# The last normalisation of a fused two-layer program is done inside the banded attention's last head group

## What was changed

- `window_stage`, last head group: after a tile's sum, DVE also aggregates its statistics, POOL takes the root tile by tile, DVE normalises the tile into `xn_all`, PE turns it, ACT and DVE write its high and low parts, POOL adds it to a running sum of tokens. The last three tiles are turned into the banks of the projection.
- For steps 2 to 5 of the first group `add_y` is moved ahead of the output's normalisation, and `normalise` of later pairs ahead of the mask.
- The stage n2 is gone. Its loads are issued at the start of `tail_stage`, in another order: router, task tables, shared weights, constant tables, then the 8 MB of expert weights. The split of the router's weights and the mean are done there too; the Gelu that warmed ACT's table is gone.
- The logits' high and low weights stand side by side in one matmul of 128 columns; `fold` adds the halves when the logits are turned.
- The experts' down weights (4 MB) are loaded later and in 7 parts, the 24 scalings of the identity come after the last row group on ACT.

```diff
@@ window_stage, PE
+            def turn_out(t):
+                pe.wait_ge(normed, NT + t + 1)
+                if t < NT - 3:
+                    pe.wait_ge(y_add, LAST + t + 3)
+                else:
+                    pe.wait_ge(u_read, 2 * N)
+                pe.wait_ge(x_lo, NT // 2 + (t if t < NT - 1 else t - 1))
+                for k in range(KD):
+                    last = nc.tensor.transpose(out_turned(t)[:, k * P:(k + 1) * P], out_n[:, t, k * P:(k + 1) * P], ident)
                 last.then_inc(turned, 1)
...
+                if n >= LAST + 4:
+                    turn_out(n - LAST - 4)
+            turn_out(NT - 3)
             out_project(N - 1)
+            turn_out(NT - 2)
+            turn_out(NT - 1)
@@ window_stage, ACT
+                if n >= LAST + 4:
+                    x_high_out(n - LAST - 4)
@@ window_stage, DVE
+            def normalise_out(t):
+                dve.wait_ge(rs, NT // 4 + t + 1)
+                nc.vector.tensor_scalar(out_n[:, t, 0:D], X[:, t, :], meanvar[:, t, 0:1], rstd[:, 1, t:t + 1],
+                                        ALU.subtract, ALU.mult).then_inc(normed, 1)
...
             for n in range(N + 1):
+                if n + EARLY_PAIRS < NT // 2:
+                    normalise(n + EARLY_PAIRS)
                 if n < N:
                     mask_max(n)
+                if 2 <= n < FILLING:
+                    add_y(n - 2)
...
-                if n >= 2:
+                if n >= LAST + 3:
+                    normalise_out(n - LAST - 3)
+                if n >= FILLING:
                     add_y(n - 2)
...
+                if n >= LAST + 4:
+                    x_low_out(n - LAST - 4)
+            normalise_out(NT - 2)
+            x_low_out(NT - 3)
             add_y(N - 1)
+            normalise_out(NT - 1)
+            x_low_out(NT - 2)
+            x_low_out(NT - 1)
@@ tail_stage, SP
+            sp.dma_start(wr[:], A["Wr"]...).then_inc(wr_in, 16)
+            sp.dma_start(w1[:], A["te_W1"]...).then_inc(te_in, 16)
...
+            for j in range(3):
+                sp.dma_start(raw[:, j, :], A["sW"][j, :, :]).then_inc(raw_in, 16)
...
-            sp.wait_ge(p_u, UNITS - GP)
-            for q in range(4):
-                down_weights(q * B * T, (q + 1) * B * T - TC)
+            early, late = 9 * GP * D, 14 * GP * D
+            sp.wait_ge(gated, NT * TOPK)
+            sp.wait_ge(p_u, UNITS - 2)
+            down_weights(early, (early + late) // 2)
+            down_weights((early + late) // 2, late)
             sp.wait_ge(p_u, UNITS)
...
             sp.wait_ge(lo, UNITS)
-            down_weights(4 * B * T + 2 * GP * D, 4 * B * T + 3 * GP * D)
-            down_weights(4 * B * T + 5 * GP * D, E_ * D)
+            down_weights(2 * GP * D, 3 * GP * D)
+            down_weights(5 * GP * D, early)
+            down_weights(late, E_ * D)
@@ tail_stage, PE
-                    for j, (w, x) in enumerate(passes((wr_hi, wr_lo), (xh, xl))):
-                        last = nc.tensor.matmul(ps_lT[:, i % 2, :], w[:, k, :], x[:, k, i * 512:(i + 1) * 512],
+                    nc.tensor.matmul(ps_lT[:, i % 2, :], wr_both[:, k, :], xh[:, k, i * 512:(i + 1) * 512],
+                                     start=(k == 0), stop=(k == KD - 1))
+                for k in range(KD):
+                    last = nc.tensor.matmul(ps_lT[0:E_, i % 2, :], wr_both[:, k, 0:E_], xl[:, k, i * 512:(i + 1) * 512],
...
+            logits(0)
+            pe.wait_ge(mean_out, 1)
+            pe.wait_ge(te_in, 96)
@@ program
-        norm_stage(nc, "n2", X, stats, ident, xh, xl, preload=(preload_route, 16 * 15),
-                   split=(wr[:], wr_hi[:], wr_lo[:]), keep=xn, mean=(ones, xmean, warm[:]))
```

More of the change, by code:

```diff
@@ L97, in rstd_of, with norm_stage @@
         nc.gpsimd.tensor_tensor(rstd[:, 1, tiles], rstd[:, 0, tiles], minus_half[:], ALU.pow).then_inc(rs, 1)
-def norm_stage(nc, tag, X, stats, ident, xh, xl, load=None, preload=None, split=None, keep=None, mean=None):
+def norm_stage(nc, tag, X, stats, ident, xh, xl, load=None, preload=None, split=None):
     with ExitStack() as ctx:
@@ L193, in _ @@
                 last.then_inc(turned, 1)
[L194 to L200, removed]
         @block.scalar
         def _(act):
-            if mean is not None:
-                nc.scalar.activation(warm, ident[0:1, 0:1], ACT.Gelu)
             for t in range(NT):
@@ L1403, in _ @@
                     high_wo(g + 1)
+            x_high_out(NT - 3)
+            x_high_out(NT - 2)
+            x_high_out(NT - 1)
+        FILLING = 6
         @block.vector
@@ L1541, in root, with root_out, sum_out @@
                 nc.gpsimd.tensor_tensor(rstd[:, 1, tiles], rstd[:, 0, tiles], minus_half[:], ALU.pow).then_inc(rs, 1)
+            def root_out(t):
+                pool.wait_ge(aggr, NT + t + 1)
+                nc.gpsimd.tensor_scalar(rstd[:, 0, t:t + 1], meanvar[:, t, 1:2], EPS, None, ALU.add).then_inc(eps_added, 1)
+                pool.wait_ge(eps_added, NT // 4 + t + 1)
+                nc.gpsimd.tensor_tensor(rstd[:, 1, t:t + 1], rstd[:, 0, t:t + 1], minus_half[:, 0:1], ALU.pow)\
+                    .then_inc(rs, 1)
+            def sum_out(t):
+                b = t // CH
+                pool.wait_ge(normed, NT + t + 1)
+                if t % CH == 0:
+                    nc.gpsimd.tensor_copy(acc[:, b, :], out_n[:, t, 0:D]).then_inc(summed, 1)
+                else:
+                    pool.wait_ge(summed, t)
+                    nc.gpsimd.tensor_tensor(acc[:, b, :], acc[:, b, :], out_n[:, t, 0:D], ALU.add).then_inc(summed, 1)
             nc.gpsimd.memset(minus_half[:], -0.5).then_inc(const, 1)
@@ L1569, in _ @@
                     combine(n + AHEAD)
+                if n >= LAST + 2:
+                    root_out(n - LAST - 2)
+                if n >= LAST + 3:
+                    sum_out(n - LAST - 3)
+            root_out(NT - 2)
+            sum_out(NT - 3)
+            root_out(NT - 1)
+            sum_out(NT - 2)
+            sum_out(NT - 1)
 AHEAD = 5
@@ L1587, with tail_stage @@
 XW = D + 8
-def tail_stage(nc, X, ident, tri, ones, own, wgu, xn, xmean, wr_split, small, planes, shared_w, spots, over_planes, A, xs, ys,
-               out):
+YR = 3
+HOMES = 2 * YR
+def tail_stage(nc, X, ident, tri, ones, wgu, xn, acc, small, planes, shared_w, rows, spots, before, A, xs, ys, out):
     with ExitStack() as ctx:
@@ L1597, in tail_stage @@
         sem = semaphores(nc, ctx, "t")
-        w1, b1, w2, b2, aff, rbias, cum, steps, number = small
-        wr_hi, wr_lo = wr_split
+        wr, w1, b1, w2, b2, aff, rbias, cum, steps, number = small
         xh, xl = planes
         s_hi, s_lo, raw = shared_w
-        place, gates, ids, total, share = spots
+        place, gates, ids, total, share, own, above, order, dest = spots
+        xT, m_th, m_hg, m_h, hT, yb = rows
         UNITS = NTC * GP
-        XR, YR = 4, 3
-        HOMES = 2 * YR
+        XR = 4
         NL = T // 512
@@ L1633, in tail_stage @@
             chosen = chosen_pad[:, PAD:PAD + NT, :]
[L1634 to L1643, removed]
+        before.close()
+        with ExitStack() as down_weights_room:
+            wd = sb("wd", [F_, E_ * D], F32, down_weights_room)
         xb = xn[:].rearrange("p (r j) d -> p r j d", j=4)
         turned_tiles = (1, 4, 7, 10, 13, 15)
-        diag = sb("diag", [P, len(turned_tiles), TOPK, P])
+        with ExitStack() as wd_room:
+            diag = sb("diag", [P, len(turned_tiles), TOPK, P], F32, wd_room)
         got = wgu[:].rearrange("p (t n) -> p t n", t=NT)
         ps = ctx.enter_context(nc.psum_tensor("t_ps", [P, 8, 512], F32))
-        ps_lT, ps_l, ps_r, ps_1, ps_e = ps[0:E_, 0:2, :], ps[:, 2:4, :], ps[:, 4:6, :], ps[:, 6, :], ps[:, 7, :]
+        ps_lT, ps_l, ps_r, ps_1, ps_e = ps[:, 0:2, :], ps[:, 2:4, :], ps[:, 4:6, :], ps[:, 6, :], ps[:, 7, :]
         ps_2, ps_3, ps_d = ps_1, ps_1, ps_1
@@ L1670, in tail_stage @@
             sem(n) for n in ("logits_read", "place_out", "ids_out", "sent", "held"))
+        wr_in, te_in, tables_in, raw_in, p_mean, mean_out = (
+            sem(n) for n in ("wr_in", "te_in", "tables_in", "raw_in", "p_mean", "mean_out"))
         p_g, p_u, p_down, e_th_out, e_hg_out, e_h_out, hi, lo, y_add, gated, shared_out = (
@@ L1698, in _ @@
         def _(sp):
+            sp.dma_start(wr[:], A["Wr"].rearrange("(k p) e -> p k e", p=P)).then_inc(wr_in, 16)
+            sp.dma_start(w1[:], A["te_W1"].rearrange("(k p) e -> p k e", p=P)).then_inc(te_in, 16)
+            sp.dma_start(b1[:], A["te_b1"].rearrange("(p a) -> p a", a=1)).then_inc(te_in, 16)
+            sp.dma_start(w2[:], A["te_W2"]).then_inc(te_in, 16)
+            sp.dma_start(b2[:], A["te_b2"].unsqueeze(0).broadcast_to([B, ND])).then_inc(te_in, 16)
+            sp.dma_start(aff[:], A["affinity"]).then_inc(te_in, 16)
+            sp.dma_start(rbias[:], A["router_bias"].unsqueeze(0).broadcast_to([P, E_])).then_inc(te_in, 16)
+            for j in range(3):
```

(110 more changed lines are left out.)

102 lines of the change are left out of this document (43 added, 59 removed).

## The computation

```python
x = x + _L1_attn_ref(_layernorm(x), ...)      # 16 heads of 128, window of 64 tokens
x = x + _L1_ffn_ref(_layernorm(x), ...)
# _L1_ffn_ref, on the normalised tokens `flat`:
xm = x.mean(axis=1)                            # mean over the 1024 tokens of each half
h1 = gelu(xm @ te_W1.T + te_b1); task_dist = softmax(h1 @ te_W2.T + te_b2)
logits = flat @ Wr.T + 0.5 * (task_dist @ affinity.T)
_, topk_idx = top_k(logits + router_bias, 4)   # 4 of 64 experts for each token
out = routed experts (64 wide each) + two shared experts on every token
```

## The kernel as it stood

| what | us |
| --- | --- |
| median of 3 runs (lowest, highest) | 2049.63 (2048.43, 2057.21) |
| profiled execution, its own time | 2056.59 |
| its span in the profile | 2054.8 |
| PE busy of 40 us, 1522 to 1562 (last five steps of the attention) | 28.24 |
| PE busy of 90 us, 1410 to 1500 (steps before them) | 90.00 |
| granted PE clock, share of full, 1560 to 1575 and 1575 to 1590 | 0.65 and 0.50 |
| first and last of 12 small loads issued in the norm stage | 1562.57 and 1567.84 |
| first matmul of the tail stage | 1585.97 |
| place of the first half's rows known (`place`, DVE L2099) | 1612.32 |
| last scatter to the experts (POOL L1754) | 1694.76 |
| 24 scalings of the identity for the end (ACT L2018), first and last | 1753.8 and 1760.5 |
| last copy of a row group on ACT; its fetches of odd tiles issued | 2016.45; 2022.30 |

### One profiled run, no edit

How to read it: one execution, slowest core, us unless ns; L and a number is a source line. 1 busy time by engine, 2 the same in 40 slices (tenths; PEclk the granted TensorE clock), 3 DMA queues, 4 the chain that set the end, 5 groups by cost and what they waited for, 6 DMA issues and landing times. The chain is left out here.

```text
span 2054.8 us, 39422 instructions
## 1 busy us (share of the span) xinstructions
PE 1791.8 (87%) x14440; PEld 1516.7 (74%) x14441; DVE 1303.9 (63%) x2649; ACT 803.4 (39%) x1962; POOL 780.5 (38%) x1037
## 2 busy tenths in 40 slices
PE   5999999999999999974899999999997618687784
PEld 3888888888888888862688888888876516576673
DVE  5877787777777788867666666666654506333334
ACT  3444444444444444423355555555552202322220
POOL 3333433343333444336524334333221570245551
PEclk9999999999999999985999999999997758888886
DMA  2100010002930000001100101000002421644426
GB/s 91 47 0 0 1 47 0 0 0 102 285 10 0 1 1 0 0 0 67 42 2 4 40 2 42 2 1 2 1 2 80 180 107 35 175 138 135 147 99 227
DMA packets 73551, 108.77 MB, mean 53 GB/s; under 512 B 25132, under 2 KB 53996, under 8 KB 72716
## 3 DMA queue, kind: packets, MB, share of 16 engines
q1 hardware_dynamic: 63100, 77.52, 13.1%
q0 software_dynamic: 9168, 25.31, 3.4%
q10 hardware_dynamic: 1152, 4.19, 0.5%
HBM read 62.30 MB, written 44.96 MB: 52 GB/s over the span
## 5 line engine op out<-in xcount | busy, mean ns | idle before, releaser
L1762 POOL DMA_INDIRECT ys<-t_yb,t_dest x127 | 121.8, 959 | 203.3 <-ACT t_yb L2012 170.9
L856 POOL TENSOR_TENSOR a_ms<-a_ms,a_esq 128x4 f32<-128x4 f32 x64 | 14.2, 222 | 444.8 <-DVE a_ms L750 444.8
L1353 ACT ACTIVATE b_prob<-b_sc,b_nmax 128x128 f32<-128x128 f32 x256 | 99.8, 391 | 137.4 <-DVE b_nmax L1442 137.4
L1437 DVE SCALAR_TENSOR_TENSOR b_sc<-b_ps_s,window_mask 128x512 f32<-128x512 f32 x64 | 44.3, 692 | 134.4 <-PE b_ps_s L1232 134.4
L1922 PE MATMUL t_ps<-t_wd,t_hT 64*128 x256 | 79.5, 462 | 45.6 <-ACT t_hT L2005 24.4
L1206 PE MATMUL b_ps_u<-xh,b_w_hi 128*128 128x512 f32 x256 | 113.1, 442 | 3.4 <-DVE b_rope L1429 2.4
L619 DVE RECIPROCAL a_rz<-a_ps_sz 128x256 f32<-128x256 f32 x64 | 112.4, 1757 | 3.8 <-PE a_ps_sz L367 3.8
L578 ACT ACTIVATE a_sq<-a_ps_og 128x512 f32<-128x512 f32 x64 | 38.2, 597 | 176.6 <-PE a_ps_og L473 161.2
L1516 POOL TENSOR_TENSOR b_Q<-b_rope 128x512 f32<-128x512 f32 x32 | 41.3, 1290 | 169.2 <-DVE b_rope L1429 169.2
L1206 PE MATMUL b_ps_u<-xl,b_w_hi 128*128 128x512 f32 x256 | 101.4, 396 | 0.0
L1206 PE MATMUL b_ps_u<-xh,b_w_lo 128*128 128x512 f32 x256 | 101.3, 396 | 0.0
(11 more groups left out here) (346 smaller groups left out, 6089.9 us busy)
## 6 DMA issues: line engine op xcount, KB each, us to landing
xs<-a_zeros SPq DMA_DIRECT2D x32, 528.0 KB, 14.6
xn_all<-xs SPq DMA_DIRECT2D x32, 528.0 KB
wgu_all<-wgu SPq DMA_DIRECT2D x4, 2048.0 KB, 15.0
b_w_raw<-Wb SPq DMA_DIRECT2D x12, 512.0 KB, 4.9
wgu_all<-ys SPq DMA_DIRECT2D x8, 512.0 KB, 11.8
wgu_all<-ys ACTq DMA_DIRECT2D x8, 512.0 KB, 12.4
X<-x SPq DMA_DIRECT2D x2, 1024.0 KB, 7.3
a_w_raw<-Wv SPq DMA_DIRECT2D x4, 512.0 KB
```

The source lines that it names most:

```text
L1353: last = nc.scalar.activation(prob[:, n % 2, h, :], sc[:, h % 2, h // 2, :], ACT.Exp, bias=nmax[:, at:at + 1], accum_out=den[:, n % 2, 0, ...
L1762: pool.indirect_dma_start(ys, bass.IndirectOffsetOnAxis(ap=dest[:, i % HOMES, j:j + 1], axis=0), yb[:, i % YR, j // 2, j % 2, :], None).th ...
```

## On the chip

Run time went up by 1.3%.

The change made the kernel slower: 2081.98 us median of 9 runs (2071.47 to 2086.45) against 2054.16 us median of 10 runs of the kernel before; the ratio is 1.0131, 95% interval 1.0112 to 1.0150. The profiled execution after has a span of 2081.3 us, 26.5 us more than the 2054.8 us before.

A forecast was written before the change was run, and what follows sets the result against it. Bound: a serial stretch from the last statistics through normalisation and the rows' places to the scatter, so a shift should reach the end. 23.6 - 7.8 - 1 - 1 - 1.7 + 1 = 13 us saved: 2036.5 us, range 2028 to 2046.

The forecast's parts named there:

- the price of the interleaved turn: Attention's last head group: two turns a tile, about 0.3 us each tile; 2.3 us in full steps, 2 us in last five.
- the last tile's chain: End of the attention: statistics, root, normalise, turn and two parts of the last tile stay exposed, about 3.5 us.
- What was removed: Normalisation stage between the last sum's statistics and the mean, 1561.6 to 1585.2: about 23.6 us saved.
- The DVE work in the steps: Last five attention steps: new normalisation stands ahead of the sum PE awaits, 0.4 us a step, 2 us.
- The exposed small loads: Start of the tail: task chain starts about 5 us late, most of it taken back; 1 us lost.
- a better clock: Tail: fewer logit matmuls at a better clock and slack behind them take back most of about 5 us.
- The scatter: After the rows' places: its stall of the other engines, 26.48 us in one wait, shifts along unchanged.
- The down weights: More of them lie ahead of the first row load, which already took 11.48 us: 1 us lost.
- The scalings on ACT: 6.9 us of scalings start at 2017 and push ACT's fetches from 2022.3 to about 2024: 1.7 us lost.
- The new order in the first steps: First steps: the new order may give 1 us.
- The way to the other side: Tail loads and later down weights hold first row group and routing over 14 us; end near 2053 us; no own chance.

## Review

### Why the prediction was wrong

- **Main cause.** The kernel became 1.31% slower because PE now waits at the end of almost every step of the attention's last head group for the sum into X, since the normalised tile is turned into the bank from which this sum reads: 22.6 us of waits over 12 turns, 1.5 us in a full step and 2.3 us in one of the last five. With the same work but the turn in another bank and in the middle of the step, the kernel took 2056.2 us instead of 2082.0, 1.0031 of the kernel before instead of 1.0131, and the tail started 23.6 us earlier. That shows that the place of the turn is the cause; how much of it is the bank and how much the moment was not tried apart.
- **The step that failed** was the price of the interleaved turn: "about 0.3 us a tile", 2.3 us in the full steps, 2 us in the last five, together with the last tile's chain 7.8 us. That counted the turn's own matmuls and a delay of the sum behind the normalisation. It left out the wait in `turn_out` for the sum of the same step, 22.6 us. The last head group grew by 37.2 us instead of the 4.3 forecast: PE waits 26.2 us before the turns, where it had waited 5.6 us for the sum and the probabilities, and the rest is the turns themselves, what stands behind each gap, and matmuls slowed by a granted clock that between 1526 and 1560 us was 0.85 instead of 1.00.
- **What was removed** was put at 23.6 us. From the last statistics to the tail's first matmul it took 4.9 us instead of 24.8, and the last tile's own chain, forecast at 3.5 us, took 3.8 of them (1596.97 to 1600.77 us). So the stage is gone as forecast, but the sum for the mean and the split of the router's weights were only moved: in the tail the logits begin 2.86 us after its first matmul instead of 0.85, and the forecast had no term for these 2.0 us.
- **The DVE work in the steps** (normalisation, aggregation) is as free as assumed in full steps: with the turns moved behind the last projection and the rest of the added DVE work left in, a full step took 8.75 us against 8.72 before the change. In the last steps 2 us were forecast for it; without the turns the last seven tiles took 3.5 us more.
- **The exposed small loads** were counted at 1 us net, because fewer logit matmuls and a better clock should give most of it back. The way from the tail's first matmul to the first rows' places grew by 9.4 us (26.4 to 35.8). With the turns mended it was 35.2 us, with five tables loaded early on top 32.0, with the old logits on top of that 28.6, and 2.0 of the 2.2 us left are the moved mean and split. The new logits save matmuls but turn 128 rows with full f32 matmuls, 3.7 us for the last eight tiles at a granted clock of 0.50, against 0.7 before at 1.00. The activation table of Gelu, no longer loaded in advance, stood in the chain with 1.28 us behind the first matmul on those tables; with the tables early it was loaded ahead again, so it is part of the 3.2 us. "A better clock" was an assumption that no row carried, and it came out the other way: after the change the clock was granted at 0.50 until 24 us into the tail (1602 to 1626 us), before it at 1.00 from 6 us into it (1592 to 1600 us).
- **The rest of the miss.** With the main cause mended the kernel still wasn't 13 us faster but 0.3% slower: the tail began 7.7 us earlier than before the change (1578.23 against 1585.97), not 16, and the longer way to the places took that away (1613.4 against 1612.3 us). Where the places came 2.7 us earlier than before the change, the whole time did not follow (1.0046), and why stays open.
- **The scatter** was to shift along unchanged, and did: from the first places to the last scatter 82.4 us before and 82.8 after.
- **The down weights** were forecast to cost 1 us at the first row load; it took 0.6 us longer (12.04 against 11.48 us). No run isolates them.
- **The scalings on ACT** were forecast to push its fetches by 1.7 us; they didn't. The fetches were issued 5.85 us after the last copy began, before (2016.45 to 2022.30) and after (2042.51 to 2048.36), and the scalings, from 2042.99 us on, began in that gap and did not hold the fetches.
- **The new order in the first steps** was forecast to give 1 us. The first statistics of the last group come 1.4 us earlier; with the same first steps it was 2.5 us when the turns had another bank and 0.8 us when they came last, and no run isolates it.
- **The way to the other side** that the prediction named, late loads that hold the routing and the first row group by over 14 us, was far smaller: 3.2 us with Gelu's table on the way to the places, 0.6 us at the first row load. The larger loss wasn't among the rivals.

### What to carry to other kernels

Before small work is put into a full engine's loop, read what each of its waits waits for in that same step, and where that stands in the other engine's order: 0.3 us of matmuls cost 2.1 us a step through a bank that another result still occupied. Give such a guest a bank that is free in the middle of the step, and where there is none, doing the work in a row at the end can be cheaper: 16 turns in a row cost 0.84 us each, against more than 2 us in the steps. The Trainium skill, Perfetto Trace Analysis, section Optimizing Tensor Performance, advises that independent matmul groups rotate through different banks so that one is read while the next runs; the run with the turns in another bank agrees, with a step of 9.4 instead of 10.8 us.

### What the runs showed of the hardware

- For PE's wait on several semaphores before the turn, the profile names the normalisation (L1487), the line that makes the tile read, though its last instruction had ended 0.44 us before the turn began and was for the next tile. The sum into X ended 0.1 us before the turn; with the wait for it taken out and the turn moved to another bank, the turn in full steps no longer waited.
- ACT's queue issued its transfers among the scalings that stand ahead of them in the program: in the kernel after, the first fetch is at 2048.36 us, while the last scalings ran until 2050.1.
